# Delta rule's front: keys' norm and split ahead of queries and values, spread copies in pairs, queries' low parts on GpSimd

## The chip, the cores and the metric

One core of a Trainium2 chip runs the whole program. The metric is device time in microseconds (us) of one execution, the median of several runs. Four engines work from queues of their own and meet at semaphores: TensorE (PE, with its weight loads as PEld), VectorE (DVE), ScalarE (ACT) and GpSimd (POOL). An engine carries out its instructions in the order in which they stand. A wait on a semaphore holds the instruction that it belongs to, and all that stand behind it on that engine.

## The reference, cut to what matters

The program is a decoder of two layers on `x` of 2 x 512 x 128. The change lies in the second layer's attention, a delta rule with 16 heads of 8 channels. Queries, keys and values are projected, run through a causal convolution of 4 taps and a silu, queries and keys are normed per head, and a state of 8 x 8 per head is carried from token to token:

```python
beta = jax.nn.sigmoid(x @ Wb.T)
q = jax.nn.silu(_short_conv(q, conv_q))
k = jax.nn.silu(_short_conv(k, conv_k))
v = jax.nn.silu(_short_conv(v, conv_v))
...
q = _l2norm(q)
k = _l2norm(k)
...
def step(S, inp):
    q_t, k_t, v_t, b_t = inp
    v_new = (v_t - jnp.einsum('bhd,bhdm->bhm', k_t, S)) * b_t[..., None]
    S = S + jnp.einsum('bhd,bhm->bhdm', k_t, v_new)
    o_t = jnp.einsum('bhd,bhdm->bhm', q_t, S)
    return (S, o_t)
```

## The kernel before

The six stages (recurrence, cross attention, ternary feed-forward, delta rule, cross attention, experts) run one after the other, with a barrier of all engines between them. The stage of the delta rule (`stage_delta_rule`) has three parts: a front that prepares keys, queries and values for all tokens, a loop over 32 tokens that runs all 32 chunks of the two batches side by side, and a tail. Nothing schedules the work: each engine's list is written out by hand, in the order of the code.

The front works on arrays with the 128 channels on the partitions and the 512 tokens of a batch along the row; "b0" and "b1" are the two batches. For keys (index 1 of `mixed`, `tanh`, `high`, `low`) and for queries (index 0) it does the same chain of steps:

- three taps added on VectorE (`add_tap`), tanh on ScalarE (`half_tanh`), silu on VectorE (`silu`), squares on ScalarE (`square`);
- the squares summed per head on TensorE against `head_sum` (8 matmuls, 16 records, since a float32 matmul shows as two), the root on ScalarE (`root_lengths`), the maximum and the reciprocal on VectorE, the widening to 8 channels on ScalarE (`widen_lengths`) and the turn into rows on TensorE (8 matmuls against the identity, counted by `length_rows`);
- the scaling on VectorE, then the split into a rounded high part (`high_part`, ScalarE) and the rest (`low_part`, VectorE), so that two fast float32r matmuls give the full precision;
- the spreading: for each component d of 8 and each batch, TensorE multiplies the high and the low part with `spread_r`, into one bank of PSUM, which holds component d of a head on all 8 partitions of that head, and the result is copied to `keys8` (component innermost, so a write takes every eighth element) or to `queries8` (component outermost, writes side by side). ScalarE copies the even components (`keep_spread`), VectorE the odd ones. Four banks (0 to 3) are used in turn.

Values have no norm: TensorE convolves them by diagonal matrices (8 matmuls), ScalarE takes the tanh and VectorE the silu. `root_beta` holds the root of the sigmoid, by which the keys are scaled too. `keep_warm` issues matmuls whose result nobody reads.

The token loop begins on VectorE with `read_state(0, 0)`, behind the last spread copy of that engine, and on TensorE with `advance(0, 0)`, behind the waits for all spread copies. In each token VectorE reads the state, finds the change and makes the update, TensorE adds it, ScalarE keeps the state, and GpSimd asks it with the queries.

## Time and profile before

| | |
|---|---|
| time before, median of 3 runs | 640.86 us (639.39 to 643.07) |
| the profiled execution's own time | 636.34 us |
| its span | 634.4 us |
| mean granted clock of TensorE | 0.97 |
| busy share of the span: TensorE, VectorE, GpSimd, ScalarE | 90%, 66%, 48%, 44% |
| the delta rule's front, from TensorE's first instruction to VectorE's first of the token loop | 391.17 to 445.74 us |

The span runs from the first to the last instruction of the one execution that the profiler took. Shares of busy time are means over six stages with different limits, so what the change is worth is read in its own stage. The granted clock is given as a share of TensorE's full 2.4 GHz.

### The profile page before, as it was taken

The numbers are of one execution on the slowest core, as the hardware profiler recorded it, in microseconds if no ns is written. First come the engines' busy times: TensorE is split into PE (matmuls) and PEld (weight loads), VectorE is DVE, ScalarE is ACT, GpSimd is POOL, SyncE is SP. The second block draws the span as 40 slices with busy tenths as digits, with TensorE's granted clock in tenths as the row PEclk, the third lists the DMA queues.
The fourth block names the chain that finished last, engine by engine and source line by source line (L and its number), as shares of the span: only waits on it lengthen the run. The fifth ranks groups of instructions, "written<-read, shape, count | busy, mean of one in ns | idle before, by whom it ended". The sixth has DMA issues, their size and how long they took to land. (4 is left out here: it accounts for less than half of the span.)

```text
span 634.4 us, 9169 instructions
## 1 busy us (share of the span) xinstructions
PE 570.3 (90%) x3372; PEld 315.0 (50%) x3372; DVE 420.6 (66%) x824; ACT 279.4 (44%) x481; POOL 307.1 (48%) x278
## 2 busy tenths in 40 slices
PE   4877989999999889999998967998899998899892
PEld 3644534444434334444435533575477777556561
DVE  6963655777747355777727986578999995446362
ACT  4112445545555245555533552668343431255251
POOL 5400207888895028788870003200599992103253
PEclk8798899999999999999999998999999998899997
DMA  8100000000000000000000000000000000091412
GB/s 212 34 1 1 1 0 1 1 1 1 1 0 0 1 1 2 1 2 1 1 1 0 2 0 0 2 1 0 1 1 1 2 1 3 6 318 49 128 39 58
DMA packets 19249, 13.82 MB, mean 22 GB/s; under 512 B 4555, under 2 KB 17685, under 8 KB 19205
## 3 DMA queue, kind: packets, MB, share of 16 engines
q1 hardware_dynamic: 16709, 10.45, 6.1%
q0 software_dynamic: 1264, 2.26, 1.3%
q10 hardware_dynamic: 1232, 0.53, 0.3%
q8 instruction: 27, 0.44, 0.3%
q14 instruction: 17, 0.14, 0.1%
HBM read 9.05 MB, written 4.71 MB: 22 GB/s over the span
## 5 line engine op out<-in xcount | busy, mean ns | idle before, releaser
L699 DVE TENSOR_REDUCE peaks<-bank 128x2 f32<-128x1024 f32 (+1 forms) x80 | 91.2, 1141 | 62.2 <-PE bank L830 49.7
L616 ACT ACTIVATE probs<-bank 128x1024 f32<-128x1024 f32 (+1 forms) x80 | 78.4, 1022 | 59.0 <-PE bank L870 48.8
L995 POOL TENSOR_TENSOR prob_sums<-prob_sums,probs 128x1024 f32<-128x1024 f32 x32 | 75.7, 2366 | 6.5 <-ACT probs L616 5.0
L888 PE MATMUL bank<-probs,values 128*64 128x512 f32 (+1 forms) x320 | 78.8, 607 | 0.0
L2005 POOL TENSOR_TENSOR dr_asked<-dr_state,queries 128x512 f32<-128x512 f32 x32 | 48.9, 1528 | 49.7 <-ACT dr_state L1580 49.4
L719 DVE RECIPROCAL sum_inverse<-squared 128x256 f32<-128x256 f32 x32 | 55.0, 1735 | 21.5 <-ACT squared L628 21.5
L992 POOL TENSOR_TENSOR prob_sums<-probs 128x1024 f32<-128x1024 f32 x16 | 38.0, 2377 | 58.9 <-ACT probs L616 58.9
L1580 ACT ACTIVATE dr_state<-bank 128x256 f32<-128x256 f32 x64 | 24.5, 383 | 47.6 <-DVE dr_padded L1706 39.6
L1875 PE MATMUL bank<-dr_xn,identity 128*128 128x256 f32 x128 | 41.4, 405 | 0.7 <-DVE dr_xn L1719 0.6
L1872 PE MATMUL bank<-dr_state,identity 128*128 128x256 f32 x128 | 38.9, 385 | 1.9 <-DVE queries L1689 1.0
L1000 POOL TENSOR_TENSOR prob_sums<-prob_sums,probs 77x1024 f32<-77x1024 f32 x16 | 37.9, 2367 | 0.3
L888 PEld LDWEIGHTS bank<-probs,values 128*64 128x64 f32 (+1 forms) x320 | 18.9, 136 | 32.9 <-issue 32.3
L860 PE MATMUL bank<-queries_high,keys_high 64*128 64x512 f32 (+1 forms) x160 | 34.4, 426 | 0.2
L830 PE MATMUL bank<-keys_high,queries_high 64*128 64x512 f32 x128 | 31.8, 493 | 2.0 <-DVE peaks L699 2.0
L74 PE MATMUL bank<-identity 128*128 128x512 bf16 x121 | 31.8, 386 | 0.0
L860 PE MATMUL bank<-queries_low,keys_high 64*128 64x512 f32 (+1 forms) x160 | 31.6, 391 | 0.0
L860 PE MATMUL bank<-queries_high,keys_low 64*128 64x512 f32 (+1 forms) x160 | 31.5, 391 | 0.0
L1713 DVE TENSOR_REDUCE bank<-dr_padded 128x32 f32<-128x288 f32 x64 | 29.1, 455 | 1.1
L1875 PEld LDWEIGHTS bank<-dr_xn,identity 128*128 128x128 f32 x128 | 20.3, 188 | 16.2 <-DVE dr_xn L1719 13.2
L1719 DVE TENSOR_TENSOR dr_xn<-bank,keys 128x256 f32<-128x256 f32 x64 | 26.8, 418 | 1.1
L123 PE MATMUL bank<-identity,deviation 128*128 128x128 f32 (+1 forms) x132 | 21.4, 327 | 6.8 <-DVE deviation L116 6.7
L1872 PEld LDWEIGHTS bank<-dr_state,identity 128*128 128x128 f32 x128 | 22.8, 189 | 8.9 <-ACT dr_state L1580 3.7
(438 smaller groups left out, 1145.8 us busy)
## 6 DMA issues: line engine op xcount, KB each, us to landing
sorted_rows<-blank_rows SPq DMA_DIRECT2D x1, 1080.0 KB, 15.0
x_wkv<-in_L_xattn_Wkv SPq DMA_DIRECT2D x2, 512.0 KB, 6.6
rt_in<-in_L_ffn_rt_gate SPq DMA_DIRECT2D x1, 1024.0 KB, 6.2
rt_in<-in_L_ffn_rt_up SPq DMA_DIRECT2D x1, 1024.0 KB, 8.7
token_out<-blank_rows SPq DMA_DIRECT2D x1, 960.0 KB, 11.0
slot_rows<-sorted_rows SPq DMA_DIRECT2D x3, 288.0 KB, 5.4
x_rows<-in_x ACTq DMA_DIRECT2D x1, 512.0 KB, 4.0
x_wq<-in_L_xattn_Wq SPq DMA_DIRECT2D x1, 512.0 KB, 3.6
```

The source lines that it names most:

```text
L74: s.nc.tensor.matmul(s.bank[:, slot, :], s.identity16[:, :], s.identity16[:, :].rearrange("p (o n) -> p o n", o=1).to_broadcast([P, SEQ // ...
L616: a(probs[0:w, n % 2, kt, :, :], bank[0:w, at:at + 2, :], ACT.Exp).then_inc(sem("probs_ready"), 1)
L699: v.tensor_reduce(target, source, AX.X, ALU.max).then_inc(sem("max_taken"), 1)
L719: v.reciprocal(inverse[:, n % 2, at], sum_rows[:, at]).then_inc(sem("sums_inverted"), 1)
L860: mm(bank[0:w, at0 + hh, :], rows[at, j, tile], columns[at, j, :], start=rows is keys_high and columns is queries_high, stop=False)
L888: ins = mm(bank[at, OUT, :], values[0:w, kt, j * P + hh * DH0:j * P + (hh + 1) * DH0], probs[0:w, n % 2, kt, hh, :], start=kt == 0, stop=k ...
L992: s.pool(nc.gpsimd.tensor_tensor(total, probs[:, side, 0, :, :], probs[:, side, 1, :, :], ALU.add))
L995: s.pool(nc.gpsimd.tensor_tensor(total, total, probs[:, side, kt, :, :], ALU.add))
L1000: nc.gpsimd.tensor_tensor(prob_sums[0:w, side, :, :], prob_sums[0:w, side, :, :], probs[0:w, side, KT - 1, :, :], ALU.add).then_inc(sem("p ...
L1872: mm(out, s.identity[:, :], S[:, token % STEPS, halves[b], :, :].rearrange("p i k d -> p (i k d)"), start=True, stop=False)
L1875: mm(out, s.identity[:, :], update[:, halves[b], :, :].rearrange("p i k d -> p (i k d)"), start=False, stop=True).then_inc(sem(f"state_adv ...
L2005: g.tensor_tensor(asked[:, token % 2, :, :, :], S[:, (token + 1) % STEPS, :, :, :], queries8[:, :, :, token:token + 1].rearrange("p d i o ...
```

## The change

The front's steps stay the same in kind and nearly all in number; their order and their grain change.

- ScalarE squares and roots for the layer norm ahead of copying the turned weights, and TensorE multiplies for the means ahead of turning the weights.
- The keys' lengths are summed, rooted, inverted and widened ahead of the queries' tanh; the keys are scaled and split ahead of the silu of queries and values. The lengths are widened by batch.
- Matmuls of the values' convolution stand around the sums of the keys' lengths, and 20 of the warming matmuls between the convolution and the spreading go, while 4 come.
- Components are spread two at a time: `PAIRS` are 16 pairs (0 to 7 of keys, 8 to 15 of queries), each in two neighbouring banks, with three such pairs of banks in turn. Pair g is multiplied when pair g - 3 has been copied (`wait_kept`). One instruction copies a pair: ScalarE the even ones and 13, VectorE the others.
- GpSimd subtracts the queries' low parts, which VectorE did.
- In the last stage TensorE waits for the experts' weights by name (`routed_loaded`) before it uses them.

```diff
+PAIRS = [(kind, b, d) for kind in ("key", "query") for b in range(BATCH) for d in range(0, DH, 2)]
+ON_ACT = [g for g in range(len(PAIRS)) if g % 2 == 0 or g == 13]
+ON_DVE = [g for g in range(len(PAIRS)) if g not in ON_ACT]
...
+def pair_banks(g):
+    first = (0, 6, 2)[g % 3]
+    return bank[:, first:first + 2, :]
+def spread_copy(g, copy):
+
+    kind, b, d = PAIRS[g]
+    at = slice(b * CHUNKS, (b + 1) * CHUNKS)
+    if kind == "key":
+        return copy(keys8[:, at, :, d:d + 2], pair_banks(g).rearrange("p k (c s) -> p c s k", s=CHUNK))
+    return copy(queries8[:, d:d + 2, at, :], pair_banks(g).rearrange("p k (c s) -> p k c s", s=CHUNK))
+
+def wait_kept(engine, last):
+
+    on_act, on_dve = (sum(g <= last for g in mine) for mine in (ON_ACT, ON_DVE))
+    if on_act:
+        engine.wait_ge(sem("pairs_on_act"), on_act)
+    if on_dve:
+        engine.wait_ge(sem("pairs_on_dve"), on_dve)
...
+        def high_part(n, j, b):
+
+            act.wait_ge(sem(("keys_scaled", "queries_scaled")[n]), b + 1)
+            a(high[:, j, b, :], mixed[:, j, b, :], ACT.Copy).then_inc(sem("dr_high"), 1)
...
+        def keep_pair(g):
+
+            act.wait_ge(sem("spread_done"), g + 1)
+            spread_copy(g, lambda out, rows: a(out, rows, ACT.Copy)).then_inc(sem("pairs_on_act"), 1)
...
         square(0, 1)
-        half_tanh(1, 0)
-        act.wait_ge(sem("values_convolved"), BATCH)
-        a(tanh[:, 2, :, :], bank[:, 2:4, :], ACT.Tanh, scale=0.5).then_inc(sem("dr_tanh"), 1)
-        square(1, 0)
         root_lengths(0)
         act.wait_ge(sem("beta_tanh"), 2)
         a(root_beta[:, :, :], root_beta[:, :, :], ACT.Sqrt, scale=0.5, bias=half[:, :]
           ).then_inc(sem("beta_ready"), 1)
-        widen_lengths(0)
+        act.wait_ge(sem("lengths_inverse"), 1)
+        for b in range(BATCH):
+            widen(a, 0, b).then_inc(sem("lengths_wide"), 1)
+        half_tanh(1, 0)
+        for b in range(BATCH):
+            high_part(0, 1, b)
+        act.wait_ge(sem("values_convolved"), BATCH)
+        a(tanh[:, 2, :, :], bank[:, 2:4, :], ACT.Tanh, scale=0.5).then_inc(sem("dr_tanh"), 1)
+        keep_pair(ON_ACT[0])
+        square(1, 0)
+        keep_pair(ON_ACT[1])
         root_lengths(1)
-        widen_lengths(1)
-
-        def keep_spread(n, b, d):
-            m = 16 * n + DH * b + d
-            act.wait_ge(sem("spread_done"), m + 1)
-            at = slice(b * CHUNKS, (b + 1) * CHUNKS)
-            a(queries8[:, d, at, :] if n else keys8[:, at, :, d],
-              bank[:, m % 4, :].rearrange("p (c s) -> p c s", s=CHUNK), ACT.Copy
-              ).then_inc(sem(("keys_spread", "queries_spread")[n]), 1)
-
-        def high_part(n, j, b):
-
-            act.wait_ge(sem(("keys_scaled", "queries_scaled")[n]), b + 1)
-            a(high[:, j, b, :], mixed[:, j, b, :], ACT.Copy).then_inc(sem("dr_high"), 1)
-
-        for n, j in enumerate((1, 0)):
-            for b in range(BATCH):
-                high_part(n, j, b)
-        for b in range(BATCH):
-            for d in range(0, DH, 2):
-                keep_spread(0, b, d)
-        for b in range(BATCH):
-            for d in range(0, DH, 2):
-                keep_spread(1, b, d)
+        keep_pair(ON_ACT[2])
+        act.wait_ge(sem("lengths_inverse"), 2)
+        for b in range(BATCH):
+            widen(a, 1, b).then_inc(sem("lengths_wide"), 1)
+        keep_pair(ON_ACT[3])
+        for b in range(BATCH):
+            high_part(1, 0, b)
+        for g in ON_ACT[4:]:
+            keep_pair(g)
...
         dve.wait_ge(sem("query_tap"), 1)
         step(add_tap(0, 1))
         add_tap(0, 2).then_inc(sem("dr_mixed"), 1)
-        silu(1, 0)
-        silu(2, 2)
-        for n in range(2):
-            dve.wait_ge(sem("lengths_rooted"), n + 1)
-            flat = lengths[:, n, :, :, :].rearrange("p t h o -> p (t h o)")
-            step(v.tensor_scalar(flat, flat, 2e-6, None, ALU.max))
-            v.reciprocal(flat, flat).then_inc(sem("lengths_inverse"), 1)
-            if n == 0:
-                dve.wait_ge(sem("beta_ready"), 1)
-                step(v.tensor_tensor(mixed[:, 1, :, :], mixed[:, 1, :, :], root_beta[:, :, :], ALU.mult))
-
...
+        invert_lengths(0)
+        dve.wait_ge(sem("beta_ready"), 1)
+        step(v.tensor_tensor(mixed[:, 1, :, :], mixed[:, 1, :, :], root_beta[:, :, :], ALU.mult))
         for b in range(BATCH):
             dve.wait_ge(sem("length_rows"), b + 1)
             v.tensor_tensor(mixed[:, 1, b, :], mixed[:, 1, b, :], bank[:, 6 + b, :], ALU.mult
                             ).then_inc(sem("keys_scaled"), 1)
         for b in range(BATCH):
-            low_part(1, b, b + 1)
+            dve.wait_ge(sem("dr_high"), b + 1)
+            v.tensor_tensor(low[:, 1, b, :], mixed[:, 1, b, :], high[:, 1, b, :].bitcast(F32),
+                            ALU.subtract).then_inc(sem("keys_low"), 1)
+        silu(1, 0)
+        silu(2, 2)
+        keep_pair(ON_DVE[0])
+        invert_lengths(1)
...
-        for b in range(BATCH):
-            for d in range(1, DH, 2):
-                m = DH * b + d
-                dve.wait_ge(sem("spread_done"), m + 1)
-                v.tensor_copy(keys8[:, b * CHUNKS:(b + 1) * CHUNKS, :, d],
-                              bank[:, m % 4, :].rearrange("p (c s) -> p c s", s=CHUNK)
-                              ).then_inc(sem("odd_keys_spread"), 1)
-            low_part(0, b, 2 + b + 1)
-        for b in range(BATCH):
-            for d in range(1, DH, 2):
-                m = 16 + DH * b + d
-                dve.wait_ge(sem("spread_done"), m + 1)
-                v.tensor_copy(queries8[:, d, b * CHUNKS:(b + 1) * CHUNKS, :],
-                              bank[:, m % 4, :].rearrange("p (c s) -> p c s", s=CHUNK)
-                              ).then_inc(sem("odd_queries_spread"), 1)
+        for g in ON_DVE[1:]:
+            keep_pair(g)
         dve.wait_ge(sem("eye_ready"), 3)
-        dve.wait_ge(sem("keys_spread"), DH)
-        dve.wait_ge(sem("odd_keys_spread"), DH)
+        wait_kept(dve, 7)
...
         mm = nc.tensor.matmul
+        for b in range(BATCH):
+            norm_mean(s, pe, k0 + b, s.x[:, b, :])
...
                start=True, stop=True).then_inc(sem("dr_projected"), 1)
         pe.wait_ge(sem("dr_diagonals"), TAPS)
         pe.wait_ge(sem("dr_padded"), 6)
-        for b in range(BATCH):
-            for tap in range(TAPS):
-                ins = mm(bank[:, 2 + b, :], diagonals[:, tap, :], padded[:, 2, b, tap:tap + SEQ],
-                         start=tap == 0, stop=tap == TAPS - 1)
-            ins.then_inc(sem("values_convolved"), 1)
-        pe.wait_ge(sem("dr_constants"), CONSTANTS)
-        for n, j in enumerate((1, 0)):
-            keep_warm(s, (8, 2)[n], 0)
+        def convolve(b, tap):
+            ins = mm(bank[:, 2 + b, :], diagonals[:, tap, :], padded[:, 2, b, tap:tap + SEQ],
+                     start=tap == 0, stop=tap == TAPS - 1)
+            if tap == TAPS - 1:
+                ins.then_inc(sem("values_convolved"), 1)
+
...
+        def spread_pair(g):
+
+            kind, b, d0 = PAIRS[g]
+            j = 1 if kind == "key" else 0
+            if g >= 3:
+                wait_kept(pe, g - 3)
+            if g == 2:
+                pe.wait_ge(sem("dr_silu"), 3)
+            for r in range(2):
+                rows = spread_r[:, d0 + r, :, :].rearrange("p h m -> p (h m)")
+                mm(pair_banks(g)[:, r, :], rows, high[:, j, b, :], start=True, stop=False)
+                ins = mm(pair_banks(g)[:, r, :], rows, low[:, j, b, :], start=False, stop=True)
+            ins.then_inc(sem("spread_done"), 1)
+
...
+        for tap in range(TAPS):
+            convolve(0, tap)
+        convolve(1, 0)
+        pe.wait_ge(sem("dr_constants"), CONSTANTS)
+        sum_lengths(0, 1)
+        for tap in range(1, TAPS):
+            convolve(1, tap)
+        length_rows(0)
+        keep_warm(s, 4, 0)
+        for b in range(BATCH):
+            pe.wait_ge(sem("keys_low"), b + 1)
+            for g in range(4 * b, 4 * b + 4):
+                spread_pair(g)
+                if g == 1:
+                    sum_lengths(1, 0)
+                elif g == 4:
+                    length_rows(1)
+        for b in range(BATCH):
+            pe.wait_ge(sem("queries_low"), b + 1)
+            for g in range(8 + 4 * b, 12 + 4 * b):
+                spread_pair(g)
         pe.wait_ge(sem("queries_scaled"), 2)
-        pe.wait_ge(sem("queries_spread"), DH)
-        pe.wait_ge(sem("odd_queries_spread"), DH)
+        wait_kept(pe, len(PAIRS) - 1)
         pe.wait_ge(sem("eye_ready"), 2)
...
-        pool.wait_ge(sem("queries_spread"), DH)
-        pool.wait_ge(sem("odd_queries_spread"), DH)
+        for b in range(BATCH):
+            pool.wait_ge(sem("dr_high"), BATCH + b + 1)
+            g.tensor_tensor(low[:, 0, b, :], mixed[:, 0, b, :], high[:, 0, b, :].bitcast(F32), ALU.subtract
+                            ).then_inc(sem("queries_low"), 1)
+        wait_kept(pool, len(PAIRS) - 1)
...
+        pe.wait_ge(sem("routed_loaded"), 48)
         turn_slots(0)
```

The order is shown at two places. First ScalarE, from the queries' tanh to the spread copies; the names are `dr_tanh` for tanh and squares, `lengths` for the roots, `wide_lengths` for the widened lengths, `dr_high` for the high parts, `keys` for `keys8`. Before:

```order
L1509 ACTIVATE dr_tanh<-dr_mixed 128x1024
L1533 ACTIVATE dr_tanh<-bank 128x1024
L1513 ACTIVATE dr_tanh<-dr_mixed 128x1024
L1517 ACT_TABLE_LOAD
L1517 ACTIVATE lengths<-bank 128x128
L1537 ACTIVATE root_beta<-root_beta,dr_half 128x1024
L1522 ACTIVATE wide_lengths<-lengths 128x1024
L1517 ACTIVATE lengths<-bank 128x128
L1522 ACTIVATE wide_lengths<-lengths 128x1024
L1554 ACTIVATE dr_high<-dr_mixed 128x512 x4
L1547 ACTIVATE keys<-bank 128x512 x8
```

And of the change, behind the widening of the keys' lengths:

```order
L1541 ACT_TABLE_LOAD
L1541 ACTIVATE dr_tanh<-dr_mixed 128x1024
L1555 ACTIVATE dr_high<-dr_mixed 128x512 x2
L1578 ACTIVATE dr_tanh<-bank 128x1024
L1560 ACTIVATE keys<-bank 128x512x2
L1545 ACTIVATE dr_tanh<-dr_mixed 128x1024
L1560 ACTIVATE keys<-bank 128x512x2
L1549 ACT_TABLE_LOAD
L1549 ACTIVATE lengths<-bank 128x128
L1560 ACTIVATE keys<-bank 128x512x2
L1498 ACTIVATE wide_lengths<-lengths 128x512 x2
L1560 ACTIVATE keys<-bank 128x512x2
```

The queries' root (L1549) now stands behind the copy of pair 2 and behind a table load, the queries' tanh behind another, and the queries' high parts come only after the last row here, the copy of pair 6. Another table load and the keys' root stand ahead of this piece, as they did ahead of the queries' root before.

Second VectorE, from the silu of queries and values on (`dr_padded` is the token loop's product). Before:

```order
L1632 SCALAR_TENSOR_TENSOR dr_mixed<-dr_tanh,dr_mixed 128x1024
L1632 SCALAR_TENSOR_TENSOR dr_mixed<-dr_tanh,bank 128x1024
L1650 TENSOR_SCALAR lengths<-lengths 128x128
L1651 RECIPROCAL lengths<-lengths 128x128
L1654 TENSOR_TENSOR dr_mixed<-dr_mixed,root_beta 128x1024
L1650 TENSOR_SCALAR lengths<-lengths 128x128
L1651 RECIPROCAL lengths<-lengths 128x128
L1664 TENSOR_TENSOR dr_mixed<-dr_mixed,bank 128x512 x2
L1659 TENSOR_TENSOR dr_low<-dr_mixed,dr_high 128x512 x2
L1669 SCALAR_TENSOR_TENSOR dr_values<-dr_mixed,root_beta 128x1024
L1675 SCALAR_TENSOR_TENSOR dr_mixed<-dr_mixed,bank 128x512 x2
L1681 COPY keys<-bank 128x512 x4
```

And of the change, from the keys' scaling on:

```order
L1686 TENSOR_TENSOR dr_mixed<-dr_mixed,bank 128x512 x2
L1690 TENSOR_TENSOR dr_low<-dr_mixed,dr_high 128x512 x2
L1656 SCALAR_TENSOR_TENSOR dr_mixed<-dr_tanh,dr_mixed 128x1024
L1656 SCALAR_TENSOR_TENSOR dr_mixed<-dr_tanh,bank 128x1024
L1486 COPY keys<-bank 128x512x2
L1663 TENSOR_SCALAR lengths<-lengths 128x128
L1664 RECIPROCAL lengths<-lengths 128x128
L1697 SCALAR_TENSOR_TENSOR dr_values<-dr_mixed,root_beta 128x1024
L1703 SCALAR_TENSOR_TENSOR dr_mixed<-dr_mixed,bank 128x512 x2
L1486 COPY keys<-bank 128x512x2 x3
L1487 COPY queries<-bank 128x2x512 x3
L1720 TENSOR_TENSOR dr_padded<-dr_state,keys 128x32x8
```

The keys' scaling and low parts moved ahead of both silus. The queries' reciprocal (the second L1663 and L1664 of the stage) stands behind the copy of pair 1 and ahead of the copies of pairs 3, 5 and 7 (`keys` x3).

## Rows read from the trace of the kernel before

**Rows 1.** Windows: stretch, its length, busy us of each engine, granted clock (PEclk).

```profile
390.00:402.00 12.00, 10.56 (x51) 6.62 (x51) 4.22 (x9) 5.11 (x12) 8.22 (x17) 0.86 0.00 1
424.00:446.00 22.00, 19.30 (x87) 13.48 (x86) 19.21 (x26) 16.37 (x23) 0.00 (x0) 1.00 0.00 1
446.00:500.00 54.00, 52.42 (x210) 35.96 (x210) 52.45 (x136) 21.10 (x65) 48.20 (x42) 1.00 0.00 1
```

**Rows 2.** Timeline of PE, 386 to 450 (start, length, instructions, idle before).

```profile
408.65 7.11 PE L1820 MATMUL bank<-dr_padded,dr_tap_diagonals 128*128 128x512 f32 x16
...
417.33 0.96 PE L1828 MATMUL bank<-head_sum,dr_tanh 128*128 128x16 f32 x8
...
424.81 1.05 PE L1844 MATMUL bank<-identity,wide_lengths 128*128 128x128 f32 x8
...
426.73 0.48 PE L1859 MATMUL bank<-dr_high,spread_r 128*128 128x512 f32 x1
...
430.47 0.50 PE L1859 MATMUL bank<-dr_high,spread_r 128*128 128x512 f32 x1 [1.64 <-ACT keys L1547]
...
437.17 0.39 PE L1859 MATMUL bank<-dr_high,spread_r 128*128 128x512 f32 x1
...
444.70 0.39 PE L1860 MATMUL bank<-dr_low,spread_r 128*128 128x512 f32 x1
```

**Rows 3.** Timeline of ACT, 380 to 450.

```profile
412.17 1.06 ACT L1513 ACTIVATE dr_tanh<-dr_mixed 128x1024 f32<-128x1024 f32 x1 [0.32 <-DVE dr_mixed L1632]
...
418.11 1.28 ACT L1517 ACT_TABLE_LOAD   x1
...
419.57 1.14 ACT L1537 ACTIVATE root_beta<-root_beta,dr_half 128x1024 f32<-128x1024 f32 x1
...
421.92 0.26 ACT L1517 ACTIVATE lengths<-bank 128x128 f32<-128x128 f32 x1
...
428.21 1.23 ACT L1554 ACTIVATE dr_high<-dr_mixed 128x512 fp32r<-128x512 f32 x2 [2.49 <-DVE dr_mixed L1675]
429.35 8.66 ACT L1547 ACTIVATE keys<-bank 128x512 f32<-128x512 f32 x8
```

**Rows 4.** Timeline of DVE, 360 to 450.

```profile
412.05 2.60 DVE L1626 SCALAR_TENSOR_TENSOR dr_mixed<-dr_padded,dr_taps,dr_mixed 128x1024 f32<-128x1024 f32 x2
415.77 1.22 DVE L1632 SCALAR_TENSOR_TENSOR dr_mixed<-dr_tanh,dr_mixed 128x1024 f32<-128x1024 f32 x1 [1.12 <-ACT dr_tanh L1509]
...
419.97 0.95 DVE L1651 RECIPROCAL lengths<-lengths 128x128 f32<-128x128 f32 x1
420.84 1.16 DVE L1654 TENSOR_TENSOR dr_mixed<-dr_mixed,root_beta 128x1024 f32<-128x1024 f32 x1
...
438.43 0.70 DVE L1659 TENSOR_TENSOR dr_low<-dr_mixed,dr_high 128x512 fp32r<-128x512 f32 x1
...
445.13 0.69 DVE L1689 COPY queries<-bank 128x512 f32<-128x512 f32 x1 [0.21 <-PE bank L1860]
445.74 0.41 DVE L1706 TENSOR_TENSOR dr_padded<-dr_state,keys 128x256 f32<-128x256 f32 x1
```

**Rows 5.** The spread copies by line: least, median, greatest ns.

```profile
L1547 ACT ACTIVATE keys<-bank x8: 1066/1246/1284, 429.3 to 436.8; 128x512 f32<-128x512 f32 x8
L1547 ACT ACTIVATE queries<-bank x8: 597/598/612, 437.8 to 444.7; 128x512 f32<-128x512 f32 x8
...
L1681 DVE COPY keys<-bank x8: 1068/1176/1227, 428.7 to 437.4; 128x512 f32<-128x512 f32 x8
```

**Rows 6.** GpSimd adding two tensors, from the costliest groups of the page.

```profile
L995 POOL TENSOR_TENSOR prob_sums<-prob_sums,probs 128x1024 f32<-128x1024 f32 x32 | 75.7, 2366 | 6.5 <-ACT probs L616 5.0
```

**Rows 7.** Clock: one window, and two timeline rows of PE of one line.

```profile
12.00:14.00 2.00, 0.27 (x3) 0.18 (x2) 1.74 (x8) 1.16 (x3) 0.00 (x0) 0.60 1.25 247
...
15.08 3.78 PE L123 MATMUL bank<-identity,deviation 128*128 128x128 f32 x16 [2.82 <-DVE deviation L116]
...
558.16 2.03 PE L123 MATMUL bank<-identity,deviation 128*128 128x128 f32 x16
```

69 lines of the change are left out of this document (29 added, 40 removed).

## The prediction, made before the change was run

> **What bounds it now.** I read the windows first. The token loop keeps VectorE busy for 52.45 of 54 us, while in the spreading part of the front (424 to 446) no engine is full: 19.30 of 22 us on TensorE, 19.21 on VectorE, 16.37 on ScalarE [rows 1]. So the stage is a chain, and the change can only move the loop's start, VectorE's first product at 445.74 [rows 4]. The three timelines then show what that start hangs on. Spreading begins on TensorE at 426.73 and stops for 1.64 us for ScalarE's first key copy [rows 2]: the key half is held by copies, since one component of keys takes 1246 ns on ScalarE and 1176 ns on VectorE, against 598 ns for one of queries [rows 5]. The query half is held by TensorE: 32 matmuls start between 437.17 and 444.70, 0.243 us each [rows 2]. Behind the last come one copy of 0.69 us and the loop [rows 4]. Everything before 391 and after the loop's start is untouched, and the last stage's new wait is on weights that landed long before, so it costs nothing.
>
> **Method.** I put the new order of each engine on the time axis of this trace, each instruction with its old duration, about 0.05 to 0.1 us from one engine to the next. Every time below is such a working, an estimate from rows.
>
> **The norm ahead.** From 390 to 402 TensorE is busy for 10.56 of 12 us [rows 1], nearly all of its 1.4 us of idling before and at its first instruction. Its work is the same in another order, so the rest comes out at the same time: 0, with 0.6 us to gain at best if ScalarE's earlier squares count. I take 0.
>
> **The keys' head start.** VectorE's last query tap ends at 414.65 as before, and the keys' squares at 413.23 [rows 3, 4].
> - TensorE has done five convolution matmuls (eight take 7.11) by 413.0, sums the keys' lengths to 415.1 (eight records start 0.1 apart) [rows 2]; root 0.26, to 415.4; maximum and reciprocal 0.95, to 416.65; the product with beta, whose root takes 1.14, to 417.75; ScalarE widens to 417.3 and 417.8 [rows 3, 4].
> - TensorE, after three more convolution matmuls, makes the rows, 1.05 a batch, to 418.6 and 419.5 [rows 2]; VectorE scales to 419.3 and 420.2.
> - ScalarE meanwhile pays a table load for tanh, 1.28, to 419.1, the queries' tanh 1.06, to 420.2, then the high parts, to 420.7 and 421.2 [rows 3]. Low part 0.70 [rows 4]: the first keys can be spread at 421.5, 5.2 us earlier than 426.73.
>
> **Where it is lost.** The queries now queue behind the keys.
> - VectorE's silus (1.22 each) follow the low parts: 423.2 and 424.3 [rows 4]. ScalarE copies pair 0 first and squares the queries by 424.9 [rows 3]. TensorE, idle from 423.4, sums from 425.0 to 426.7, and only then multiplies pair 2, to 427.75.
> - ScalarE copies pair 2, to 429.0, loads the table again, 1.28, and has the queries' root at 430.6, where before it was done at 422.2 [rows 3]. VectorE inverts by 431.8, ScalarE widens, TensorE (idle from 429.4 to 432.5) makes rows by 433.6 and 434.5; VectorE has done the values in between and scales queries by 434.3 and 435.2.
> - Only then does VectorE copy pair 3, to 436.3, which frees the banks for pair 6. Pair 6 is multiplied to 437.5, ScalarE copies it to 438.8, and only then makes the queries' high parts, 439.35 and 439.95. Before, they began at 428.21 [rows 3].
> - GpSimd's subtraction: two inputs of 1024 take 2366 ns [rows 6], so 1.2 for 512, against 0.70 on VectorE [rows 4]. Ready at 440.6 and 441.85. Price on this path 0.5; it takes 1.4 us of work off VectorE, which is not what is waited for here.
> - The query half starts at 440.65 instead of 437.17. It is the same 32 matmuls, so 7.1 to 7.5 us to its last start; three pairs of banks hide the copies (a pair each 0.97 us on TensorE, each engine has about two pair times for a copy of 1.1 to 1.2). The last copy is now of two components, 1.22 against 0.69. The loop then starts at 449.6, at 449.4 to 449.8. The schedule alone costs **3.9 us**.
>
> **The price of a pair copy.** No row shows one. A contiguous copy of 1024 is not below 1.06 us (ScalarE's pass over 1024) [rows 3]; two single key copies are 2.49 us [rows 5]. I take 1.24, because a pair writes to as many separate places as one single key copy did. Four of them lie on the path above (pairs 0, 2, 3, 6), so the ends are 0.7 us less and 5 us more. The Trainium skill, SBUF — State Buffer, in its section on the DMA port swizzle, says that accesses run at full speed when at least two in a row fall into one 16-byte line; by that rule a key pair would cost 1.06, and the sum would be about 0.7 lower. The trace agrees in so far as a write to every eighth element doubles the copy [rows 5].
>
> **The clock.** The old front had TensorE at its full clock throughout with a gap of 1.64 us [rows 1, 2]. At 12 us into the span, a gap of 2.82 us went with a fall of the granted clock (0.60 in that window), that is from 2.4 to 1.2 GHz, and the 16 matmuls behind it took 3.78 us, against 2.03 elsewhere at the full clock [rows 7]. The new order has gaps of 1.6, 3.1, 1.1 and 2.3 us within 16 us and 16 fewer warming matmuls. I count one such fall on the path, either ahead of the queries' rows (16 such matmuls) or of the first query pairs: 3.78 - 2.03 = **1.7 us**; bounds 0 and 3.5 (two falls). The skill's page TensorE: Matmul & The Clock Gate, in its section on oscillation, says the same of kernels whose matmuls wait between bursts, which speaks against this change.
>
> **Sum.** 0 + 3.9 + 1.7 = 5.6 us. The profiled execution, 636.34, would become 641.9. The runs' median is 640.86, 4.5 above it; I put the same difference on it: **646.5 us**.
>
> **The rivals.**
> - *The clock holds.* For it: one gap of 1.64 us did no harm. Then the schedule alone: 640.86 + 3.9 = 644.8, from 644 to 645.5. Chance 0.17.
> - *Worse:* two falls, or pair copies near the price of two singles (against it: fewer separate places). 640.86 + 3.9 + 3.5 to 5 = 648 to 650. Chance 0.12.
> - *The table loads are hidden.* ScalarE's two added loads (2.56 us) could run while it would wait anyway. Against it: by the order both stand with work ready on either side, and the loads in the trace take 1.28 us of the engine [rows 3]. If neither counts and the clock holds, 640.86 + 3.9 - 2.6 = 642.2, within the bound of no change. Chance 0.11. It decides from 0.7 us hidden.
> - *Faster:* the keys' lead reaches the end. If the queries' parts came before the eight key pairs were through, the 16 pairs would run on from 421.5: with pair copies of 1.2 us over two engines 8 key pairs take 7.8 us at TensorE's 0.97, the query half 7.5, and the loop starts about 438.5: 7 us earlier, 634. It turns on one thing, the queries' low parts being ready by 437 for no loss, by 430 for all of the gain. For it: the copies, which bound the key half before, are halved. Against it: ScalarE's order, which puts the high parts behind pair 6. Chance 0.07.
> - The forecast has the remaining 0.53, with a range of its own of 644.5 to 649.
>
> **How the numbers follow.** A measurement of this kernel can tell about 0.5% (3.2 us) from no change, so slower begins at 644.1. Slower: 0.51 of the forecast, 0.10 of the held clock's 0.17, 0.12 of the worse: 0.73. Same: 0.02 + 0.07 + 0.10 = 0.19, the rest of the table loads' case falling to faster's side: 0.08. The range reaches down to the hidden loads, 641.8, and up to 650: it leaves out the faster case and the tails of the worst.
>
> **What would show it.** Right: the first spreading matmul about 5 us earlier than before on the common axis (counted from the front's first instruction, at 30.3 us instead of 35.6); the queries' root over 8 us later; gaps of TensorE of about 3 us ahead of the queries' rows and 2 us ahead of the first query pair; the loop's start 58.5 us plus the clock's part behind the front's first instruction, instead of 54.6; the loop as long as before. Wrong: a pair copy far from 1.24; a subtraction on GpSimd far from 1.2; the clock at 1.0 throughout; a loop start before 54.6; or a difference outside the front, in the loop above all, which I count as unchanged.

## The result

The changed kernel took **649.03 us** (median of 4 runs, 648.31 to 650.47) against 640.76 for the kernel before beside it (4 runs, 639.39 to 643.07): ratio 1.0113, 95% interval 1.0073 to 1.0153. That is slower, by between 0.7 and 1.5%. Measured again in a later set it was 1.0136 [1.0083, 1.0190]. I had forecast 5.6 us more; here the medians say 8.3, the ratio 7.2. All ratios in this text are those on record, taken over fast runs alone, and not quotients of the medians. Its profiled execution took 649.23 us, span 647.5, mean granted clock 0.95.

Windows of the changed kernel, columns as in [rows 1]: the norm; the stretch in which the kernel before did its spreading, and three short pieces of that stretch; the token loop.

```profile
390.00:402.00 12.00, 10.66 (x54) 6.63 (x52) 4.87 (x10) 5.11 (x12) 8.23 (x17) 0.86 0.01 1
424.00:446.00 22.00, 15.83 (x63) 12.42 (x64) 8.79 (x10) 8.90 (x12) 2.50 (x2) 0.78 0.00 1
430.00:432.00 2.00, 2.00 (x6) 1.52 (x6) 0.00 (x0) 1.98 (x2) 0.00 (x0) 0.50 0.00 0
434.00:442.00 8.00, 5.03 (x28) 3.88 (x28) 5.36 (x6) 3.15 (x6) 0.22 (x1) 1.00 0.00 0
444.00:446.00 2.00, 2.00 (x6) 1.61 (x5) 0.00 (x0) 0.92 (x1) 0.28 (x1) 0.50 0.04 8
454.00:508.00 54.00, 52.50 (x210) 35.67 (x209) 52.49 (x136) 21.27 (x66) 48.40 (x43) 1.00 0.00 1
```

Against [rows 1], TensorE is busy in 424 to 446 for 15.83 us instead of 19.30, at a granted clock of 0.78 instead of 1.00. Twice, from about 426 to 433 (0.74 is the mean of 432 to 434) and from 443 to 447, it fell to 0.50, 1.2 GHz. Such a stretch is called a fall below. The loop is as it was.

The changed kernel's timeline of TensorE, then of ScalarE, VectorE and GpSimd.

```profile
391.83 3.51 PE L81 MATMUL bank<-residual,mean_weights 128*128 128x512 f32 x4 [1.12 <-PEq L1105]
...
401.62 5.39 PE L1833 MATMUL bank<-dr_xn,dr_w_t 128*128 128x512 f32 x12 [0.23 <-DVE dr_xn L134]
...
421.71 0.50 PE L1878 MATMUL bank<-dr_high,spread_r 128*128 128x512 f32 x1 [1.09 <-DVE dr_low L1690]
...
425.09 2.59 PE L1850 MATMUL bank<-head_sum,dr_tanh 128*128 128x16 f32 x16 [1.26 <-ACT dr_tanh L1545]
427.52 0.77 PE L1878 MATMUL bank<-dr_high,spread_r 128*128 128x512 f32 x1
...
432.36 0.63 PE L1879 MATMUL bank<-dr_low,spread_r 128*128 128x512 f32 x1
434.77 2.02 PE L1864 MATMUL bank<-identity,wide_lengths 128*128 128x128 f32 x16 [1.78 <-ACT wide_lengths L1498]
...
438.80 0.47 PE L1878 MATMUL bank<-dr_high,spread_r 128*128 128x512 f32 x1 [1.08 <-DVE keys L1486]
...
443.10 0.66 PE L1878 MATMUL bank<-dr_high,spread_r 128*128 128x512 f32 x1 [2.22 <-POOL dr_low L2042]
...
451.88 0.39 PE L1879 MATMUL bank<-dr_low,spread_r 128*128 128x512 f32 x1
```

```profile
422.94 1.16 ACT L1560 ACTIVATE keys<-bank 128x1024 f32<-128x1024 f32 x1 [0.58 <-PE bank L1879]
...
429.61 1.11 ACT L1560 ACTIVATE keys<-bank 128x1024 f32<-128x1024 f32 x1 [4.58 <-PE bank L1879]
430.73 1.28 ACT L1549 ACT_TABLE_LOAD   x1
432.03 0.28 ACT L1549 ACTIVATE lengths<-bank 128x128 f32<-128x128 f32 x1
433.02 1.10 ACT L1560 ACTIVATE keys<-bank 128x1024 f32<-128x1024 f32 x1 [0.72 <-PE bank L1879]
434.01 1.13 ACT L1498 ACTIVATE wide_lengths<-lengths 128x512 f32<-128x512 f32 x2
440.00 1.14 ACT L1560 ACTIVATE keys<-bank 128x1024 f32<-128x1024 f32 x1 [4.86 <-PE bank L1879]
441.01 1.14 ACT L1555 ACTIVATE dr_high<-dr_mixed 128x512 fp32r<-128x512 f32 x2
```

```profile
424.44 1.22 DVE L1486 COPY keys<-bank 128x1024 f32<-128x1024 f32 x1
432.34 0.23 DVE L1663 TENSOR_SCALAR lengths<-lengths 128x128 f32<-128x128 f32 x1 [6.68 <-ACT lengths L1549]
...
452.31 1.22 DVE L1487 COPY queries<-bank 128x1024 f32<-128x1024 f32 x1 [2.41 <-PE bank L1879]
453.45 0.41 DVE L1720 TENSOR_TENSOR dr_padded<-dr_state,keys 128x256 f32<-128x256 f32 x1
```

```profile
441.78 2.50 POOL L2042 TENSOR_TENSOR dr_low<-dr_mixed,dr_high 128x512 fp32r<-128x512 f32 x2 [40.50 <-ACT dr_high L1555]
```

The first spreading matmul stands at 421.71, 5.0 us ahead of 426.73 [rows 2]; the loop starts at 453.45, 7.7 us behind 445.74 [rows 4]. Between them TensorE stops four times: for the queries' squares (1.26 us), for the widened lengths (1.78), for a key copy (1.08) and for the low parts (2.22). ScalarE has the queries' root at 432.03 behind its second key copy and a table load, and makes the high parts at 441.01, behind its last key copy, which itself waited 4.86 us for TensorE. That is a ring: TensorE waits for the queries' lengths before it multiplies keys, ScalarE waits for those keys, and the queries' next step stands behind them on ScalarE.

**By stretches.** The spans of the two profiles differ by 13.1 us: the front begins 0.66 later, the norm takes 0.65 less (9.79 against 10.44, from the front's first instruction to the first projection), the front from the first projection (401.62 against 401.61) to the loop 7.70 more, the loop 0.03, the tail behind it 5.02 more (34.42 against 29.40), the rest 0.34. The tail's instructions weren't changed. What differs there is the clock, window by window (before, then the changed kernel):

```profile
534.00:545.00 11.00, 8.82 (x372) 7.09 (x372) 5.42 (x28) 1.14 (x2) 0.00 (x0) 0.53 0.02 4
```

```profile
542.00:563.00 21.00, 18.09 (x410) 15.29 (x411) 7.09 (x30) 3.03 (x6) 0.00 (x0) 0.51 0.01 3
```

In before the low stretch of the tail lasts about 10 us (a mean of 0.53 over 11), here about 20 (0.51 over 21). So this profile's difference is 7.05 us in the front with its norm, and 5.0 in code that is the same in both. I come back to that below.

### The profile page after: what moved, and what is told of

The parts are those of the page before. It is cut to its first block and busy times, and to the rows that moved or that the text cites. A ratio compares the mean times of both kernels' runs of the same rounds, so it can differ in the third digit from the quotient of the medians.

```text
span 647.5 us, 9135 instructions
## 1 busy us (share of the span) xinstructions
PE 576.7 (89%) x3354; PEld 322.6 (50%) x3356; DVE 414.4 (64%) x813; ACT 278.0 (43%) x478; POOL 309.9 (48%) x280
## 3 DMA queue, kind: packets, MB, share of 16 engines
q1 hardware_dynamic: 16709, 10.45, 6.0%
## 5 line engine op out<-in xcount | busy, mean ns | idle before, releaser
L74 PE MATMUL bank<-identity 128*128 128x512 bf16 x105 | 28.3, 400 | 0.0
```

## The experiments

In this table "front" is the time from the first projection on TensorE to VectorE's first product of the loop, "tail" from the loop's end to the next stage; both come from each kernel's timelines. Ratios are to the kernel before on the same chip, whose median there was 643.57 us for e1, e2, e3 and e5, 643.27 for e4, e6, e7 and e8, 643.52 for e9 to e11, and 644.07 for e12 (17 runs, two of which took 940 and 3049 us).

| kernel | front | loop | tail | median us (runs) | ratio [95%] |
|---|---|---|---|---|---|
| before | 44.13 | 78.39 | 29.40 | 640.76 (4) | 1 |
| after | 51.83 | 78.42 | 34.42 | 649.03 (4) | 1.0113 [1.0073, 1.0153] |
| e1 warmed | 48.45 | 78.44 | 34.62 | 648.47 (11) | 1.0103 [1.0064, 1.0142] |
| e2 root first | 50.26 | 78.38 | 34.59 | 651.02 (7) | 1.0119 [1.0076, 1.0162] |
| e3 low parts on VectorE | 47.81 | 79.62 | 30.39 | 648.61 (10) | 1.0103 [1.0066, 1.0140] |
| e4 pairs alone | 42.16 | 79.62 | 35.40 | 645.97 (12) | 1.0063 [1.0028, 1.0099] |
| e5 queries' chain first | 42.32 | 79.61 | 30.40 | 640.81 (12) | 0.9958 [0.9927, 0.9989] |
| e6 one component at a time | 56.02 | 78.45 | 30.31 | 654.16 (1) | |
| e7 e5, warmed | 41.31 | 78.43 | 34.07 | 641.93 (12) | 1.0001 [0.9967, 1.0036] |
| e8 norm as before | 50.32 | 78.44 | 29.97 | 646.15 (1) | |
| e9 after again | 50.17 | 78.39 | 34.52 | 650.88 (6) | 1.0136 [1.0083, 1.0190] |
| e10 before again | 44.05 | 78.38 | 29.24 | 641.85 (12) | 1.0009 [0.9963, 1.0056] |
| e11 squares behind | 42.86 | 78.43 | 34.33 | 643.12 (12) | 0.9998 [0.9962, 1.0034] |
| e12 e5 again | 42.32 | 79.62 | 30.00 | 639.62 (12) | 0.9984 [0.9941, 1.0026] |

**e1: the order kept, TensorE kept busy in three of its stops.**

```
                         if g == 1:
+                            keep_warm(s, 6, 4)
                             sum_lengths(1, 0)
                         elif g == 4:
+                            keep_warm(s, 12, 4)
                             length_rows(1)
+                keep_warm(s, 9, 4)
```

> The change with 27 warming matmuls put into three of TensorE's gaps (6 ahead of the queries' length sums, 12 ahead of the queries' rows, 9 ahead of the first query pair), nothing else. Theory A (the schedule costs 3.9 us, two falls of TensorE's clock in the front cost the other 3.8 of the 7.7 us by which the token loop starts late): the granted clock stays at 1.0 from 398 us to the loop, the second component's matmuls start 0.23 us apart everywhere, the loop starts 3 to 4 us earlier than in the changed kernel, at 449.5 to 450.5, and the time is 645 (ratio to before 1.006). Rival (the clock only stretches work that is waited for anyway, the order is all): the clock holds and the loop still starts within 1 us of 453.4, time 648 to 649.

```profile
424.00:432.00 8.00, 8.00 (x45) 5.52 (x44) 3.01 (x3) 4.60 (x5) 0.00 (x0) 1.00 0.01 2
432.00:440.00 8.00, 6.50 (x36) 4.55 (x35) 5.90 (x7) 2.86 (x5) 0.00 (x0) 1.00 0.00 0
```

The clock stayed at 1.00 in the whole front, which fell from 51.83 to 48.45: 3.4 us of it were the clock's. The filling matmuls held nothing up: the queries' sums start 23.50 us behind the first projection, in after 23.47. What is left against before, 4.3 us, is the order's price (forecast: 3.9). The time missed its forecast of 645: 648.47. Its tail is after's, so the tail isn't the reason; its profile began the front at 393.17 us instead of 391.83 and took 2.3 us more behind the tail, both in code that wasn't changed.

**e2: the queries' root ahead of the third pair's copy.**

```
-                keep_pair(ON_ACT[1])
                 root_lengths(1)
+                keep_pair(ON_ACT[1])
```

> The change with two ScalarE instructions swapped: the queries' root ahead of the copy of pair 2. Theory A (the loop's start hangs on the queries' chain of root, inverse, widening, rows and scaling, which queues behind key copies): the table load moves into ScalarE's idle time and the queries' root comes right behind the sums, 2.4 to 4 us earlier than at 432.0, and the loop starts 2 to 4 us earlier, time 645 to 647. Rival (ready key pairs or the copies bound the front): the root comes earlier and the loop starts within 0.7 us of 453.4, time about 648.5.

The root comes as soon as the sums are there, and the front reads 1.6 us shorter, both falls still in it. But the first fall is shorter here than in after's first profile. Against after's second profile (e9 below), which has falls like these and a front of 50.17, nothing is gained: TensorE starts the queries' rows 31.58 us behind the first projection, there 31.47. The widening still stands behind the copy of pair 4, which waits for TensorE, so the root's place is worth nothing by itself. The rival was right, and theory A's 2 to 4 us were not; the time didn't fall (1.0119).

**e3: the queries' low parts on VectorE.**

```
-                for g in ON_DVE[1:]:
+                for g in ON_DVE[1:3]:
+                    keep_pair(g)
+                for b in range(BATCH):
+                    dve.wait_ge(sem("dr_high"), BATCH + b + 1)
+                    v.tensor_tensor(low[:, 0, b, :], mixed[:, 0, b, :], high[:, 0, b, :].bitcast(F32),
+                                    ALU.subtract).then_inc(sem("queries_low"), 1)
+                for g in ON_DVE[3:]:
                     keep_pair(g)
...
-                    g.tensor_tensor(low[:, 0, b, :], mixed[:, 0, b, :], high[:, 0, b, :].bitcast(F32), ALU.subtract
-                                    ).then_inc(sem("queries_low"), 1)
```

> The change with the queries' two low parts back on VectorE, between the copies of pairs 5 and 7, GpSimd without them. Theory A: GpSimd's 1.25 us against VectorE's 0.69 is worth 0.5 to 0.7 us, on the path; loop start 452.7 to 453.0, time 648.3. Rival (moving work off VectorE is what the front needed, so the copy of pair 7 comes late and holds pair 10): no gain or a loss of up to 0.7 us, time 649 to 650.

VectorE's subtractions and TensorE's first query pair in e3:

```profile
443.75 1.29 DVE L1709 TENSOR_TENSOR dr_low<-dr_mixed,dr_high 128x512 fp32r<-128x512 f32 x2 [1.87 <-ACT dr_high L1555]
```

```profile
444.50 0.50 PE L1884 MATMUL bank<-dr_high,spread_r 128*128 128x512 f32 x1 [1.55 <-DVE dr_low L1709]
```

TensorE stops 1.55 us instead of 2.22, and the clock doesn't fall there: from the first query pair to the loop it takes 8.73 us (444.50 to 453.23), in after 10.35 (443.10 to 453.45). So this fall costs 1.6 us and the subtraction on GpSimd 0.7. In this profile the fall came in the loop instead, which is 1.2 us longer. The front is 4.0 us shorter than after's; the 1.7 beyond these two is the first fall, shorter here as in e2.

**e4: the kernel before with the pair copies alone** (helpers `pair_banks`, `spread_copy`, `wait_kept` as in the change; everything else in the old order).

```
-                    for d in range(0, DH, 2):
-                        keep_spread(0, b, d)
...
+                for g in ON_ACT:
+                    keep_pair(g)
```

> The kernel before with the pair copies and their three pairs of banks alone; its order, its table loads, its warming matmuls and its low parts on VectorE stay. Theory A (pair copies cost 1.1 to 1.25 us each and are the good part of the change; the loss is all order and clock): the spreading becomes TensorE's, 0.95 us a pair behind one first wait for a copy, and from the first projection to the loop it takes 42.5 to 43.2 us instead of 44.1; time 1 to 1.5 us less than before, ratio 0.998. Rival (the pairs themselves hold the change back, since three buffers of two are less fine than four of one and the last copy is longer): 44.5 us or more, ratio over 1.001.

The front is 2.0 us shorter than before's (forecast: 0.9 to 1.6): the pairs alone are a gain where they stand. The median is 2.7 us longer than the 643.27 beside it all the same (forecast: 1 to 1.5 shorter); its profile has a fall in the loop (+1.2) and the long tail (+6.0). Whether those come with the order or by chance, 12 runs don't tell.

**e5: the queries' chain ahead of the key copies.** On ScalarE each step of the queries moves ahead of one key copy, on VectorE pair 3 ahead of the queries' scaling.

```
-                keep_pair(ON_ACT[0])
                 square(1, 0)
-                keep_pair(ON_ACT[1])
+                keep_pair(ON_ACT[0])
                 root_lengths(1)
-                keep_pair(ON_ACT[2])
+                keep_pair(ON_ACT[1])
...
-                keep_pair(ON_ACT[3])
+                keep_pair(ON_ACT[2])
                 for b in range(BATCH):
                     high_part(1, 0, b)
-                for g in ON_ACT[4:]:
+                for g in ON_ACT[3:]:
...
+                keep_pair(ON_DVE[1])
...
-                for g in ON_DVE[1:]:
+                for g in ON_DVE[2:]:
```

> The change with its parts kept (keys first, pair copies, GpSimd subtracting) and the queries' chain moved ahead of key copies: on ScalarE the queries' squares ahead of pair 0, their root ahead of pair 2, their high parts ahead of pair 6; on VectorE pair 3 ahead of the queries' scaling. Theory A (the loss is order alone and the keys' head start is real): TensorE runs the 16 pairs nearly without a stop, the clock holds, the loop starts at 443 to 444, 2 to 3 us earlier than in the kernel before, time 637.5 to 639, faster than both. Rival (pair copies or TensorE bound the spreading at the old pace, or the clock falls all the same): loop start at 446 or later, time 641 or more.

TensorE in e5, the queries' sums, their rows, the first and the last spreading behind them; then ScalarE's root and first high part:

```profile
424.01 2.26 PE L1850 MATMUL bank<-head_sum,dr_tanh 128*128 128x16 f32 x16 [0.71 <-ACT dr_tanh L1545]
...
430.26 1.95 PE L1864 MATMUL bank<-identity,wide_lengths 128*128 128x128 f32 x16
431.97 0.47 PE L1878 MATMUL bank<-dr_high,spread_r 128*128 128x512 f32 x1
...
441.84 0.39 PE L1879 MATMUL bank<-dr_low,spread_r 128*128 128x512 f32 x1
```

```profile
426.31 0.28 ACT L1549 ACTIVATE lengths<-bank 128x128 f32<-128x128 f32 x1
...
432.08 0.63 ACT L1555 ACTIVATE dr_high<-dr_mixed 128x512 fp32r<-128x512 f32 x1 [0.51 <-DVE dr_mixed L1703]
```

TensorE runs from 424.01 to 442.2 without a stop. The front is 42.32 us, 9.5 less than after's (7.9 less than its second profile's) and 1.8 less than before's, with one fall in it and one in the loop's first tokens. The loop starts at 443.41, as theory A had it; that the clock would hold was wrong, and the median of 640.81 is above its 637.5 to 639.

**e11: e5 with the squares behind the first key copy again.**

```
-                square(1, 0)
                 keep_pair(ON_ACT[0])
+                square(1, 0)
```

> The version with the queries' chain first (front 42.32 us, ratio 0.9958), but ScalarE squares the queries behind the first key pair copy again, as in after; the root stays ahead of the third pair's copy, the high parts ahead of the seventh's, and VectorE's second odd pair ahead of the queries' scaling. If each step of the queries' chain that is put behind a key copy costs in the order of that copy, the stretch is 43.4 to 44.5 us (one copy of 1.1 more) and the ratio 0.997 to 1.000. If the longer stop at the queries' sums brings a second fall of the clock, 45 to 47 us, 1.001 to 1.005. If squares hardly matter, since the kept banks bound the keys there, 42.3 to 42.8 us, 0.996.

42.86 us: the squares' place is worth 0.5, near the third of the cases. e2 and e11 differ by the widening, the high parts and VectorE's pair 3 being ahead of the key copies, and by 7.4 us of front. Some 1.6 us of that is the second fall, which e11 has not; the rest, 5.8, is the ring, broken by these three moves together. Which of them does how much wasn't separated.

**e7: e5 with 14 warming matmuls in its stops**, by `keep_warm` as in e1.

```
+                        if n == 1 and tile % 4 == 3:
+                            keep_warm(s, 1, 4)
...
-                keep_warm(s, 4, 0)
+                keep_warm(s, 8, 0)
...
+                            keep_warm(s, 3, 4)
                             sum_lengths(1, 0)
...
+                keep_warm(s, 5, 4)
```

> The reordered kernel (queries' chain ahead of the key copies) with 14 warming matmuls more: 4 ahead of the first key pair, 3 ahead of and 2 among the sums of the queries' lengths, 5 behind the last pair. Theory A (clock falls are caused by TensorE's gaps and its sparse sums, and cost what is left): the clock stays at 1.0 from the first projection into the loop, which starts 40.5 to 41.5 us behind the first projection (42.3 without, 44.1 before) and lasts 78.4 us; ratio to before 0.991 to 0.994. Rival (the falls come at any time and warming matmuls only add work): clock falls in the front all the same, or 42 us or more.

No low clock between 354 and 534; the front is 41.31, the shortest. With the clock at 1.00 in both, e1 and e7 differ by the order, and by where the filling matmuls stand: 7.1 us. Yet the ratio is 1.0001, not the 0.991 to 0.994 forecast. Its profile has the long tail, 34.07, and began the front at 397.43 us, 6.3 later than before's, after stages that are the same.

**e6: the key pair copy written one component after the other.**

```
-                return copy(keys8[:, at, :, d:d + 2], pair_banks(g).rearrange("p k (c s) -> p c s k", s=CHUNK))
+                return copy(keys8[:, at, :, d:d + 2].rearrange("p c s k -> p k c s"),
+                            pair_banks(g).rearrange("p k (c s) -> p k c s", s=CHUNK))
```

> The change with the key pair's copy written one component after the other (512 writes to every eighth element, then 512 more) in one instruction, instead of the two components of a token side by side. If the cost of a key copy is one price for each separate place that it turns to (theory A), the ScalarE copy goes from 1.1 to 2.2 to 2.5 us and VectorE's from 1.2 to 2.1 to 2.4, and the loop starts 3 to 5 us later. Rival (the price of key copies before came from the two engines working at once, not from where they write): the copies stay at 1.1 to 1.3 us.

Groups of copies in after, then in e6 (busy us, mean ns of one, idle before):

```profile
L1560 ACT ACTIVATE queries<-bank 128x1024 f32<-128x1024 f32 x5 | 4.9, 1025 | 5.4 <-PE bank L1879 5.4
L1486 DVE COPY keys<-bank 128x1024 f32<-128x1024 f32 x4 | 4.8, 1218 | 1.1 <-PE bank L1879 1.1
L1560 ACT ACTIVATE keys<-bank 128x1024 f32<-128x1024 f32 x4 | 4.5, 1127 | 10.7 <-PE bank L1879 10.7
```

```profile
L1561 ACT ACTIVATE keys<-bank 128x1024 f32<-128x1024 f32 x4 | 8.2, 2045 | 11.6 <-PE bank L1880 11.6
L1486 DVE COPY keys<-bank 128x1024 f32<-128x1024 f32 x4 | 7.9, 2024 | 0.3 <-PE bank L1880 0.3
```

Same elements and banks: 2045 ns against 1127 on ScalarE, 2024 (2002 by its median) against 1218 on VectorE. The copy now reads its banks in the order in which the queries' copies read theirs, and those take 1025 ns, so it is the writes that cost. The front is 4.2 us longer than after's, a further fall of the clock (451 to 455) in it.

**e8: the norm's order as before.**

```
-                for b in range(BATCH):
-                    norm_mean(s, pe, k0 + b, s.x[:, b, :])
                 pe.wait_ge(sem("dr_loaded"), 16 * 8)
...
+                norm_all_pe(s, pe, k0, 7)
```

> The change with the layer norm's order put back (weights turned first). Theory A (the norm's part is worth little): from TensorE's first instruction to the first projection 10.4 us as before where the clock is low there (9.8 in the change), so 0.6 us lost; the rest of the front as in the change, 51 to 52 us, or less by what a clock fall that stays out gives. Rival (the norm's order is worth nothing, the 0.6 us is the clock's phase): 9.8 us or less at the same clock.

```profile
391.78 0.96 PE L1814 MATMUL bank<-identity,dr_w_rows 128*128 128x128 f32 x4 [1.12 <-PEq L1105]
...
402.23 1.96 PE L1825 MATMUL bank<-dr_xn,dr_w_t 128*128 128x512 f32 x4 [0.23 <-DVE dr_xn L134]
```

10.45 us, as before's 10.44 (391.17 to 401.61), against 9.79 in after, a low clock over the first 3 to 4 us in all three. The norm's move gains 0.65.

The rest of this front has after's order, and TensorE's rows and first query pair in it:

```profile
433.61 3.75 PE L1856 MATMUL bank<-identity,wide_lengths 128*128 128x128 f32 x16 [3.05 <-ACT wide_lengths L1498]
...
443.82 0.50 PE L1870 MATMUL bank<-dr_high,spread_r 128*128 128x512 f32 x1 [2.22 <-POOL dr_low L2034]
```

Here the clock fell once, from about 433 to 440, and the fall lies on the rows and the pair behind them: a stop of 3.05 us, then 3.75 us for the rows instead of 2.02. That is the one fall that the prediction put there. The front is 50.32, 1.9 us longer than e1's.

**e9, e10, e12: after, before and e5 again, unchanged.**

> The changed kernel, unchanged, run again: a second profile and more times. If the two falls of the clock in the front come with this order of instructions, the profile shows them again at the same places (behind the queries' sums and behind the second stop), and the stretch from the first projection to the start of the chunk loop is 51 to 52.5 us (before 44.13, after 51.83). If they were chance, the stretch is 48 to 50 us with one fall or none. The tail behind the loop (34.42 us in after's first profile, 29.40 in before's) has the same instructions in both kernels: if its length is chance, it is 29.4 to 30.4 or 34.1 to 35.4 us, whatever it was in the first profile. Ratio expected 1.009 to 1.013.

> The kernel before, unchanged, measured against itself: what a ratio of this kernel is worth. If the times of one chip are fair draws, the ratio is within 0.997 to 1.003 and its interval holds 1. If the pairs-alone kernel's 1.0063 came of the same scatter, a ratio of up to 0.005 either way can stand here with nothing changed. Profile: front 44.1 us with no low clock from 424 to 446, tail 29.4 to 30.4 or 34.1 to 35.4 us.

> The version with the queries' chain ahead of the key copies (front 42.32 us, ratio 0.9958), unchanged, on another chip. Its front is 1.8 us shorter than before's 44.13, so if the rest draws from the same lengths as before's, the ratio is near 0.997, and the interval of this run overlaps that of the first, 0.9927 to 0.9989. If 0.9958 was the luck of its rounds, the ratio is 0.999 to 1.004. Profile: front 42 to 43 us, with one fall of the clock or none in it, and the loop 78.4 us, or 79.6 where a fall lies in its first chunks.

TensorE in e9: the front's first instruction, the stretch behind the queries' sums, their rows, and the first query pair.

```profile
396.48 1.96 PE L81 MATMUL bank<-residual,mean_weights 128*128 128x512 f32 x4 [1.12 <-PEq L1105]
...
431.10 0.63 PE L1879 MATMUL bank<-dr_low,spread_r 128*128 128x512 f32 x1
...
433.66 0.63 PE L1879 MATMUL bank<-dr_low,spread_r 128*128 128x512 f32 x1
436.06 2.02 PE L1864 MATMUL bank<-identity,wide_lengths 128*128 128x128 f32 x16 [1.78 <-ACT wide_lengths L1498]
...
444.43 0.58 PE L1878 MATMUL bank<-dr_high,spread_r 128*128 128x512 f32 x1 [2.25 <-POOL dr_low L2042]
```

Both falls come again, but the first begins at about 431 (a step of 0.43 us instead of 0.23) and runs partly into the stop that ends at 436.06, which costs nothing. The front is 50.17, below the 51 to 52.5 forecast: against e1's 48.45 the clock's part is 1.7 us here and 3.4 in the first profile. The rows show where. They start 31.34 us behind the first projection in e1, 31.47 here and 33.15 in the first profile, so the first fall costs 0.1 or 1.8; from the first query pair to the loop it is 8.77 in e1, 10.33 here and 10.35 there, so the second costs 1.6 both times. The front also begins 4.65 us later than in the first profile of the same kernel (396.48 against 391.83). Before against itself is 1.0009 with an interval of 0.9 points: that is what a ratio is worth here. e5 is 0.9958 and 0.9984: the front repeats to the hundredth, a gain in the time is likely but within 0.5% and not firm.

## Why the prediction came out

The direction and the front's mechanism were right. The front with its norm came out 7.05 us longer in the first profile (7.70 less 0.65), and the front alone 6.0 longer in the second, against 5.6 forecast. That the whole came out at 649.03 isn't explained by the front alone: part of the 7.2 us and more that the ratios give lies in stretches that the change doesn't touch, and there the forecast was met by luck as much as by working.

**Right: the schedule, 3.9 us.** e1 has the order without the falls and is 4.3 longer than before. Step by step: keys spread at 421.7 (421.5 foretold); queries' root at 432.0 (430.6; the fall had slowed the key pair whose copy stands ahead of it, and without the fall, in e1, it comes 29.0 us behind the first projection, as foretold); subtractions on GpSimd 1.25 each (1.2); the last copy 1.22 (1.22); the loop as long as before. The stops of TensorE stood where I had put them; the one ahead of the rows was 1.78 us instead of 3.1, since slowed matmuls filled the rest of it, and 3.05 in e8, where the fall came later. "Faster" was refuted for the reason given, ScalarE's order: with the queries' parts ahead, in e5, the pairs do run on, and the start is early. But it gained 1.8 us where I had put 7. My working for it had left out that the queries' sums and rows stay on TensorE's path, some 1.8 us each; a stop of 0.7 ahead of the sums and 1.0 for the fall (e5 against e7) make up the rest.

**Price right, count short: the clock, 1.7 us.** "I count one such fall on the path." There were two in both profiles of this kernel. Together they cost 3.4 us in the first, the upper bound of 3.5, and 1.7 in the second, the forecast's own value, because one of the two fell mostly into a stop. e8 has the single fall that I had described, for 1.9. So the price of one fall was right (1.6 to 1.9 in this order, where it lies on work that is waited for). The count was one too low in the first profile, and where the falls come, and so how much of them lands in a stop, varies from one execution to the next. The first profile is the half of the rival *worse* that named two falls, and 649.03 lies in its 648 to 650, just outside the forecast's own 644.5 to 649. The rival's other half, dear pair copies, is refuted. A fall did not stay within 16 matmuls: at 427.52 to 432.36 twelve spreading matmuls start some 0.43 us apart instead of 0.23. The Trainium skill, TensorE: Matmul & The Clock Gate, in its section on oscillation, warns of bursts with waits between them; the trace agrees in kind, though the stops ahead of the first fall are of 1.09 and 1.26 us, shorter than the waits of the page's example. Before had one stop of 1.64 us and kept its clock [rows 1, 2]. With the measured sizes the front's sum is 4.3 + 1.7 to 3.4 = 6.0 to 7.7, less 0.65 for the norm.

**Off by little:** the pair copy. 1.10 to 1.16 us on ScalarE and 1.22 on VectorE, against 1.24 taken and 1.06 at best. The rule that I had set against it (the Trainium skill, SBUF — State Buffer, section on the DMA port swizzle) comes closer than my count of separate places: two neighbours written one behind the other cost almost what a copy without gaps does (queries' pairs: 1.025), and e6, the same places visited singly, doubles it. The norm: 0 taken, 0.65 gained, its bound of 0.6.

**Refuted:** hidden table loads. The second load stands at 430.73, right behind a copy and ahead of the root that TensorE's rows wait for. Even with it hidden, in e2, the front isn't shorter at like falls, since the widening waits for a key copy.

**Not foreseen, and open: what the unchanged stretches take.** I had called a difference outside the front a sign of being wrong, and the tail shows one of 5.0 us. Its unchanged instructions took 29.2 to 30.4 us in seven profiles (before twice, e3, e5 twice, e6, e8) and 34.1 to 35.4 in the other seven (after twice, e1, e2, e4, e7, e11). The three kernels that were profiled twice fell on the same side both times, which hints that the front's length has a say in it, but before's own runs in one set go from 637.15 us at a mean clock of 0.970 to 646.71 at 0.948, so the total of one kernel varies by more than the tail does. Were the 5 us always the changed kernel's and never before's, the medians would lie some 12 us apart, not 8. The three stages ahead of the front, the same in all kernels, vary as much: the front begins at 391.2 to 393.2 us in eight profiles (before twice, after, e1, e4, e5 twice, e8) and at 396.5 to 398.9 in six (e2, e3, e6, e7, e9, e11), with a mean granted clock up to there of 0.98 in before and after and 0.95 in e9. That comes with the execution and not with the kernel, since after has both (391.8, and 396.5 in e9). What decides either wasn't found. A version's gain in the front can drown in both: e7's profile has the late start and the long tail, e4's the long tail. No run separates what each median holds of them.

## What to carry to other kernels

When two chains share an in-order engine, put each step of the later chain ahead of the bulk copies of the earlier one, as soon as its input exists. Here that was worth 7.1 us of front at an even clock (e1 against e7), and 7.9 to 9.5 with the falls, with no instruction changed. Move the whole chain: one step alone can be worth nothing (the root, e2) or little (the squares, e11), when the next step still stands behind a copy. Before you credit a change with a gain, compare it with a profile that has the same falls; e2's 1.6 us were those of a shorter fall. Count each stop of TensorE amid short bursts as a possible fall of the clock, not one for all of them. And judge a change of 1% stage by stage in the trace; the whole time here moves by as much with the clock alone.

## What the hardware showed that I had not expected

- Copying 2 x 512 floats to neighbouring places of every eight cost 1.13 us on ScalarE (after); the same places written one component after the other cost 2.05 (e6). The order of the writes decides, not the set of places.
- Stops of 1.09 and 1.26 us, with 8 spreading matmuls between them and the sums' 16 records of 16 columns behind, went ahead of a fall of the granted clock to 0.50 (after, at 426); with three of the stops filled (27 matmuls, e1) it held 1.00 for the whole front.
- A fall of the clock cost between 0.1 us, where it ran into a stop (e9), and 1.9 us, where it lay on work that was waited for (e8).
- The same tail ran with about 10 or 20 us at the low clock, a difference of 5 us of 640, and the same first three stages took from 391.2 to 398.9 us.
